# Two groups of tiles from the norm to the dispatch, roots ahead of copies, and row sums tile by tile in a graph-attention and mixture-of-experts kernel

### Which function is being tuned?

```python
def gnn(X, S):                       # X is the layer norm of x, S the adjacency matrix
    R = S + eye(N); R = R / R.sum(-1, keepdims=True)
    Xf = Xa = X; Z = 0
    for n in range(2):
        probs = softmax((Xa @ W1.T @ W2.T) @ (Xa @ W3.T).T)
        A = probs * keep_top_p(probs, 0.9); A = A / A.sum(-1, keepdims=True)
        Xf = R @ Xf;  Xa = A @ Xa
        Z = Z + Xf @ U1[n].T + Xa @ U2[n].T
    return layernorm(X + Z) * ln_g + ln_b

def ffn(x):                          # x is the layer norm of the rows
    logits = x @ Wr + br
    top, idx = top_k(logits, 2); gates = softmax(top)
    for e in range(64):
        y = relu(x @ W1[e] + b1[e]) @ W2[e] + b2[e]
        out = out + combine[:, e:e + 1] * y     # the gate where e was chosen, else 0
    return out

x = x + gnn(layernorm(x), adj)
x = x + ffn(layernorm(x))
```

### What was edited?

The norm, router, ranks, slots and dispatch run in two groups, tiles 0 to 5 and tiles 6 to 10. VectorE takes the norms of both groups first, then the first group's choices, gates and slots, then the second's. The second norm's subtraction and scaling move from VectorE to ScalarE, as one activation with scale and bias for each tile. The router's bias enters as a matmul with one row, and the choices read the logits from PSUM. The ranks' matmuls take the choices and the sums of them as two waits. ScalarE's roots and row copies stand between the last tiles' attention copies. At the start the roots of the first norm are put ahead of the copies of the mixed matrices, and the third bank's transposes behind the first queries. In step 1 VectorE inverts the row sums tile by tile from PSUM, ScalarE scales while it copies, and GpSimd adds tile by tile. GpSimd adds the bias to the residual.

```diff
+FRONT = ((0, 6), (6, T))
...
-            gp.wait_ge(s_rinv, 1)
-            gp.wait_ge(s_rc[0], T)
-            nc.gpsimd.tensor_tensor(a1[:, :, :], a1[:, :, :], rinv[:, :].unsqueeze(2).broadcast_to([P, T, D]), ALU.mult)
-            gp.drain()
-            nc.gpsimd.tensor_tensor(g[:, :, 0:D], g[:, :, 0:D], a1[:, :, :], ALU.add).then_inc(s_s1, 1)
+            for i in range(T):
+                gp.wait_ge(s_rc[0], i + 1)
+                nc.gpsimd.tensor_tensor(g[:, i, 0:D], g[:, i, 0:D], a1[:, i, :], ALU.add).then_inc(s_s1, 1)
...
-            for i in range(T):
+            for i in range(3):
                 add_attention(i)
+            gp.wait_ge(s_xr, 16)
+            gp.wait_ge(s_w, 16 * WEIGHTS)
+            nc.gpsimd.tensor_tensor(xres, xres, bs[:, :].unsqueeze(1).broadcast_to([P, T, D]), ALU.add).then_inc(s_xrb, 1)
+            for i in range(3, T):
+                add_attention(i)
 
             gp.wait_ge(s_zeroed, 16)
 
+            def send(k, i):
+                gp.indirect_dma_start(out=slot_x, out_offset=bass.IndirectOffsetOnAxis(ap=slot_i[:, k, i:i + 1], axis=0),
+                                      in_=sent[:, i, :], in_offset=None, bounds_check=E * CAP - 1, oob_is_err=False).then_inc(s_sent, 16)
+
             def dispatch(r):
-                for k in range(2):
-                    held(gp, s_slot, 2 * r + k + 1)
-                    for i in range(T):
-                        gp.indirect_dma_start(out=slot_x, out_offset=bass.IndirectOffsetOnAxis(ap=slot_i[:, k, i:i + 1], axis=0),
-                                              in_=sent[:, i, :], in_offset=None, bounds_check=E * CAP - 1, oob_is_err=False).then_inc(s_sent, 16)
+                for part, (a, b) in enumerate(FRONT):
+                    if isinstance(r, int):
+                        held(gp, s_slot, part + 1)
+                    elif part == 0:
+                        held(gp, s_slot, r + len(FRONT))
+                    for k in range(2):
+                        for i in range(a, b):
+                            send(k, i)
...
-            for c in range(NB):
+            for c in range(2):
                 pe.wait_ge(s_norm, c + 1)
                 transposed(f0, "x", c)
             pe.wait_ge(s_mixc, 2)
-            for c in range(NB):
-                queries(0, c)
+            queries(0, 0)
+            pe.wait_ge(s_norm, 3)
+            transposed(f0, "x", 2)
+            queries(0, 1)
+            queries(0, 2)
...
+            def rows_transposed(part):
+                a, b = FRONT[part]
+                ob = claim_set("xn", part)
+                for i in range(a, b):
+                    pe.wait_ge(s_xn, i + 1)
+                    nc.tensor.transpose(ob[0:D, (i - a) * P:(i - a + 1) * P], xn[:, i, 0:D], ident).then_inc(s_tp["xn"], 1)
+
+            def router(part):
+                a, b = FRONT[part]
+                ob = set_of("xn", part)[:, 2 * BANK:2 * BANK + (b - a) * E]
+                nc.tensor.matmul(ob, ones[0:1, :], brs[0:1, :].unsqueeze(1).broadcast_to([1, b - a, E]), start=True, stop=False, skip_group_check=True)
+                for i in range(a, b):
+                    pe.wait_ge(s_te["xn"], 2 * part + 1 + (i - a >= BANK // P))
+                    last = nc.tensor.matmul(ob[:, (i - a) * E:(i - a + 1) * E], t_a[:, i * P:(i + 1) * P], wrs[:, :], start=False, stop=True, skip_group_check=True)
+                last.then_inc(s_rl, 1)
+
+            def ranks(part):
+                a, b = FRONT[part]
+                ob = psum[:, 6 + part, 0:(b - a) * E]
+                pe.wait_ge(s_m, part + 1)
+                nc.tensor.matmul(ob, tri, mm[:, a:b, :], start=True, stop=False)
+                pe.wait_ge(s_macc, part + 1)
+                last = nc.tensor.matmul(ob, ones, macc[:, a:b, :], start=False, stop=True)
+                if b == T:
+                    last = nc.tensor.matmul(psum[:, 6 + part, (b - a) * E:(b - a + 1) * E], ones, macc[:, T, :], start=True, stop=True)
+                last.then_inc(s_rk, 1)
+
+            rows_transposed(0)
             attention(1, T - 1)
+            router(0)
             pe.wait_ge(s_part, len(part_turn))
...
+            rows_transposed(1)
+            router(1)
+            ranks(0)
+            ranks(1)
             pe.wait_ge(s_cb, 1)
...
-                nc.scalar.activation(rrow[0:m, i:i + 1], ob[0:m, D:D + 1], ACT.Copy)
-                nc.scalar.activation(a1[0:m, i, :], ob[0:m, 0:D], ACT.Copy).then_inc(s_rc[0], 1)
+                act.wait_ge(s_rinv, i + 1)
+                nc.scalar.activation(a1[0:m, i, :], ob[0:m, 0:D], ACT.Copy, scale=rinv[0:m, i:i + 1]).then_inc(s_rc[0], 1)
...
+            std(1, *BANK_TILES[0])
+            std(2, *BANK_TILES[1])
             act.wait_ge(s_mixed, 1)
             nc.scalar.activation(half_mix, out_of("half_mix")[0:DA, 0:D], ACT.Copy).then_inc(s_mixc, 1)
             act.wait_ge(s_mixed, 2)
             nc.scalar.activation(whole_mix, out_of("whole_mix")[:, 0:D], ACT.Copy).then_inc(s_mixc, 1)
-            for c, (a, b) in enumerate(BANK_TILES):
-                std(c + 1, a, b)
-            for c in range(NB):
-                copy_bank("x", c)
+            copy_bank("x", 0)
+            std(3, *BANK_TILES[2])
+            copy_bank("x", 1)
+            copy_bank("x", 2)
...
+            def rows_normalised(part):
+                act.wait_ge(s_shift, part + 1)
+                for i in range(*FRONT[part]):
+                    nc.scalar.activation(xn[:, i, :], x1[:, i, :], ACT.Identity, scale=rstd[:, i:i + 1], bias=shift[:, i:i + 1]).then_inc(s_xn, 1)
+
+            def rows_copied(part):
+                a, b = FRONT[part]
+                ob = set_of("xn", part)
+                for c, d in ((a, a + BANK // P), (a + BANK // P, b)):
+                    act.wait_ge(s_tp["xn"], d)
+                    nc.scalar.activation(t_a[:, c * P:d * P], ob[:, (c - a) * P:(d - a) * P], ACT.Copy).then_inc(s_te["xn"], 1)
+
+            def gate_exp(part):
+                a, b = FRONT[part]
+                act.wait_ge(s_gd, part + 1)
+                nc.scalar.activation(gexp[:, a:b], gdiff[:, a:b], ACT.Exp).then_inc(s_ge, 1)
+
+            for i in range(T - 2):
                 kept_copy(1, i)
                 if i >= 1:
                     attention_copy(1, i - 1)
+            std(NB + 1, *FRONT[0])
+            kept_copy(1, T - 2)
+            attention_copy(1, T - 3)
+            std(NB + 2, *FRONT[0])
+            kept_copy(1, T - 1)
+            rows_normalised(0)
+            attention_copy(1, T - 2)
+            rows_copied(0)
             attention_copy(1, T - 1)
...
+            std(NB + 3, *FRONT[1])
+            std(NB + 4, *FRONT[1])
+            rows_normalised(1)
+            rows_copied(1)
+            gate_exp(0)
+            gate_exp(1)
...
+            def row_sum(i):
+                m = rows(i)
+                dve.wait_ge(s_r[0], i + 1)
+                V.reciprocal(rinv[0:m, i:i + 1], out_of("r", 0, i)[0:m, D:D + 1]).then_inc(s_rinv, 1)
+
             for i in range(T):
                 maxima(1, i)
+                if i >= 1:
+                    row_sum(i - 1)
             open_bracket(1, 0)
+            row_sum(T - 1)
             bisect(1, 0, 0)
             bisect(1, 0, 1)
-            dve.wait_ge(s_rc[0], T)
-            V.reciprocal(rinv[:, 0:T - 1], rrow[:, 0:T - 1])
-            V.reciprocal(rinv[0:LAST, T - 1:T], rrow[0:LAST, T - 1:T])
-            V.drain().then_inc(s_rinv, 1)
...
+            def x1_of(part):
+                a, b = FRONT[part]
+                for i in range(a, b):
+                    dve.wait_ge(s_added, part_turn["a", 1, i] + 1)
+                    stats_of(hrow, i, i + 1)
+                aggregate(a, b)
+                for i in range(a, b):
+                    V.scalar_tensor_tensor(out=tmp[:, i, :], in0=hrow[:, i, :], scalar=mv[:, i, 0:1], in1=gs[:, :], op0=ALU.subtract, op1=ALU.mult)
+                invert_std(NB + 2 * part + 1, a, b)
+                for i in range(a, b):
+                    V.scalar_tensor_tensor(out=x1[:, i, :], in0=tmp[:, i, :], scalar=rstd[:, i:i + 1], in1=xres[:, i, :], op0=ALU.mult, op1=ALU.add)
+                settle()
+                stats_of(x1, a, b)
+                aggregate(a, b)
+
+            def shift_of(part):
+                a, b = FRONT[part]
+                invert_std(NB + 2 * part + 2, a, b)
+                V.scalar_tensor_tensor(out=shift[:, a:b], in0=mv[:, a:b, 0], scalar=-1.0, in1=rstd[:, a:b], op0=ALU.mult, op1=ALU.mult).then_inc(s_shift, 1)
+
+            def choices(part):
+                a, b = FRONT[part]
+                logits = set_of("xn", part)[:, 2 * BANK:2 * BANK + (b - a) * E].rearrange("p (t e) -> p t e", t=b - a)
+                dve.wait_ge(s_rl, part + 1)
+                for i in range(a, b):
+                    V.max(top[:, i, :], logits[:, i - a, :])
+                settle()
+                V.tensor_tensor(gdiff[:, a:b], top[:, a:b, 1], top[:, a:b, 0], ALU.subtract).then_inc(s_gd, 1)
```

(163 more changed lines are left out.)

### What does the profiler show before the change?

How to read it: one execution, slowest core, us unless ns; L and a number is a source line. 1 busy time by engine, 2 the same in 40 slices (tenths; PEclk the granted TensorE clock), 3 DMA queues, 4 the chain that set the end, 5 groups by cost and what they waited for, 6 DMA issues and landing times. The chain is left out here.

```text
span 493.4 us, 7171 instructions
## 1 busy us (share of the span) xinstructions
PE 320.3 (65%) x2092; PEld 266.0 (54%) x2092; DVE 322.8 (65%) x1481; ACT 146.2 (30%) x349; POOL 114.5 (23%) x137
## 2 busy tenths in 40 slices
PE   1897399879999963199400999532432499999500
PEld 0443378777667751199400999532231289999500
DVE  3688676751999989999996996476541055554203
ACT  2274343533243441021000344311010045555300
POOL 0030000000000000752100013100077347777750
PEclk9999688999999996589855799955655599999855
DMA  9960000000000000000491000000014497730005
GB/s 293 413 264 10 3 1 3 1 3 1 1 2 1 2 1 1 0 1 1 167 421 67 1 1 1 9 0 1 1 39 138 124 266 270 273 105 22 21 14 170
DMA packets 15112, 38.41 MB, mean 78 GB/s; under 512 B 2947, under 2 KB 9718, under 8 KB 12628
## 3 DMA queue, kind: packets, MB, share of 16 engines
q1 hardware_dynamic: 11476, 31.44, 17.2%
q10 hardware_dynamic: 832, 3.56, 3.0%
q0 software_dynamic: 2752, 2.84, 1.9%
HBM read 31.06 MB, written 8.57 MB: 80 GB/s over the span
## 5 line engine op out<-in xcount | busy, mean ns | idle before, releaser
L1042 DVE MAX8 cand<-psum 128x8 f32<-128x26 f32 (+5 forms) x715 | 79.8, 193 | 5.0 <-PE psum L478 4.7
L478 PE MATMUL psum<-t_a,t_q 128*128 128x512 f32 x132 | 54.3, 553 | 6.9 <-ACT probs L688 6.9
L499 PEld LDWEIGHTS psum<-g,adj 128*128 128x128 f32 (+3 forms) x484 | 56.0, 189 | 2.1 <-issue 0.4
L499 PE MATMUL psum<-g,adj 128*128 128x129 f32 (+6 forms) x484 | 56.2, 276 | 0.0
L823 ACT ACTIVATE adj<-psum,probs 128x96 f32<-128x96 f32 x128 | 36.7, 337 | 59.0 <-PE psum L647 58.0
L512 PE MATMUL psum<-cs,probs 128*128 128x128 f32 (+1 forms) x242 | 35.1, 301 | 23.0 <-DVE probs L1136 10.8
L688 ACT ACTIVATE probs<-psum,negmax 128x1354 f32<-128x1354 f32 x22 | 30.6, 1389 | 55.7 <-DVE negmax L1045 55.7
L728 ACT ACTIVATE p_t<-psum 128x1280 f32<-128x1280 f32 x22 | 27.2, 1237 | 61.6 <-PE psum L512 61.6
L512 PEld LDWEIGHTS psum<-cs,probs 128*128 128x128 f32 (+1 forms) x242 | 30.4, 154 | 24.8 <-DVE probs L1129 13.5
L478 PEld LDWEIGHTS psum<-t_a,t_q 128*128 128x128 f32 x132 | 23.7, 190 | 32.5 <-issue 23.4
L404 POOL TENSOR_TENSOR a<-a,rinv 128x1408 f32<-128x1408 f32 x1 | 2.5, 2538 | 164.2 <-DVEq L1193 164.2
(11 more groups left out here) (200 smaller groups left out, 478.5 us busy)
## 6 DMA issues: line engine op xcount, KB each, us to landing
adj<-in_ew SPq DMA_DIRECT2D x14, 1024.0 KB, 7.0
adj<-in_adj_t SPq DMA_DIRECT2D x1, 6770.0 KB
slot_x<-p_t SPq DMA_DIRECT2D x1, 3168.0 KB, 32.1
probs<-slot_x ACTq DMA_DIRECT2D x4, 792.0 KB, 10.2
p_t<-in_ew SPq DMA_DIRECT2D x2, 1024.0 KB
g<-token_y SPq DMA_DIRECT2D x2, 512.0 KB, 4.4
g<-in_x SPq DMA_DIRECT2D x1, 704.0 KB, 4.8
a<-in_x SPq DMA_DIRECT2D x2, 256.0 KB, 4.2
```

The lines of the kernel that those rows point to most:

```text
L478: nc.tensor.matmul(ob[:, c0:c0 + w], t_q[:, i * P:(i + 1) * P], t_a[:, c0:c0 + w], start=True, stop=True).then_inc(s_lg[n], 1)
L499: last = nc.tensor.matmul(ob[0:m, 0:D + 1 - n], adj[0:rows(c), c, i * P:i * P + m], v[0:rows(c), c, :], start=(c == 0), stop=(c == T - 1))
L1042: V.max(cand[:, i, 8 * k:8 * k + 8], ob[:, c0 + w * c // parts:c0 + w * (c + 1) // parts])
```

### What were the times without the change?

| what | value |
|---|---|
| median of 3 runs | 494.7 us |
| profiled execution, its own time | 495.24 us |
| span of the profile | 493.4 us |
| busy TensorE matmul / weight load | 320.3 us / 266.0 us |
| busy VectorE | 322.8 us (65%) |
| busy ScalarE | 146.2 us (30%) |
| busy GpSimd | 114.5 us (23%) |
| granted TensorE clock, mean | 0.823 of full speed |
| 316 to 358 us: VectorE busy, TensorE busy | 29.27 us, 12.31 us |
| 358 to 389 us: GpSimd busy, VectorE busy | 22.74 us, 6.66 us |

### Did it help?

The kernel now needs 4.9% less time.

The changed kernel takes 469.2 us (median of 4 runs, 468.7 to 470.08 us) against 493.56 us before (median of 4 runs). The ratio is 0.9507, with a 95% interval of 0.9466 to 0.9547: 4.9% faster. The profiled execution took 470.08 us, with a span of 468.3 us. The experiments were timed later, each beside 11 runs of the kernel before (medians 495.03 us, and 494.6 us for the last one); one of the eleven behind 495.03 us took 525.93 us at a lower clock and does not enter the ratios.

A forecast was written before the change was run, and what follows sets the result against it. The prediction took the kernel to be bound by a serial front end, mostly on VectorE, with the stores behind it. It summed 20 us (grouping) + 4 us (start) = 24 us, 494.7 - 24 = 470.7 us, predicting 471 us, range 465 to 479 us.

The forecast's parts named there:

- the front end in two groups: Norm to slots split by tiles: first store leaves near 336 us, 22 us earlier, second group's slots hidden behind 12 stores.
- the push of the last attention product: On TensorE, the first group's transposes stand ahead of the last attention product and push it by about 3 us.
- the first group's choices: Ahead of the first store: choices, sums, gates and slots of six tiles take 11 us, about 6/11 of the old stretch.
- The second group's norm: After the last attention product: takes some 6.5 us, ending near 325 us on the old time scale.
- step 1's row sums: Under VectorE's search: small reciprocals cost what one GpSimd pass fewer gives back, about 0.
- the start: ScalarE's square roots ahead of the two matrix copies bring about 4 us, carried through to the end.
- the stores: VectorE's work now overlaps the train of stores and may slow them by 1 to 2 us, leaving 20 us.
- The way to the other side: Blocked ScalarE and TensorE, repeated fixed steps, GpSimd collision, stores slower by half (14 us): 500 us; chance of slower 0.02.

### Why the prediction came close, and which of its steps missed

The forecast was 471 us in a range of 465 to 479 us, and 469.2 us was measured. Its main cause was right, and several of its terms were not. Their errors cancel, so that the total came within 2 us is in part luck.

**The main cause: the front end in two groups.** The kernel is faster because the first store now waits for the slots of six tiles and no longer of eleven, and because the norm of these six runs beside the last attention tiles. The forecast put most of the gain in the stretch from the last attention sum to the first store, and said that the stores would leave behind six tiles' choices instead of eleven's, with the other five hidden behind the first 12 stores. That is what happened: the stretch fell from 42.50 to 19.18 us, 23.3 us of the 25.1 us by which the traced spans differ. Two runs divide it. With all stores held until both groups had their slots, the stretch was 29.45 us and the kernel took 477.99 us, 8.8 us more than the changed one. With the last attention put first, the kernel took 465.05 us, and 474.59 us when the first group's norm also had to wait for all of attention, 9.5 us more. By the stretches these are 10.3 and 9.9 us (the second less 0.8 us by which the norm slows the last attention tile). The 3.2 us that are left of 23.3 us were not tried apart; the merged steps, such as both choices' slots in one set of instructions, fall there.

**Missed: the push of the last attention product.** The forecast gave 3 us for the first group's transposes ahead of the last product on TensorE. The product did start 3.3 us late (309.36 us, where the one ahead of it ended at 306.07 us). What the forecast left out is the clock: TensorE was busy for 1.79 us of the 3.30 us ahead, and the product then ran at a mean clock of 0.60 (levels of 1.2 and 2.4 GHz mixed) and took 4.26 us instead of the 2.46 us that it adds when the last two run back to back. That makes 5.1 us behind the last transposes. Another 0.5 us had gone in the product of the second tile (3.88 us against 3.40 us before, the clock at 0.50 in its first 2 us against 0.68), so that a lead of 6.9 us at VectorE's first masking was 1.3 us at the last sum. ScalarE also idled 2.53 us for the group's variance before it copied the last masked tile. With this tile's attention first in both queues, the kernel took 465.05 us, 4.2 us less, and the first store stood as far behind the last sum as before, so the early place of those norm steps bought nothing there.

**Missed: the first group's choices.** Six tiles' choices, gates and slots were put at 11 us and took 12.47 us (321.30 to 333.77 us). The second group's norm, put at 6.5 us, took 6.4 us (314.59 to 320.97 us). Of the 22 us forecast for the first store from the grouping alone, 17.7 us came (24.6 us less the 6.9 us of lead ahead of it): of the missing 4.3 us, 2.6 us are in the push, 1.5 us here, and the rest between the norm and the choices.

**Missed: step 1's row sums.** The forecast called them neutral. They are worth about 4 us: alone on the kernel before they gave 490.59 us against 495.03 us (2.3 to 5.3 us by the interval), with the first masking 3.8 us earlier. What held VectorE's search up was not the small reciprocals but two GpSimd passes over all 11 tiles. The search instruction takes both its inputs from SBUF and took 2.99 and 3.34 us beside them instead of 0.66 us. Now the additions go tile by tile, nine of the eleven beside VectorE's maxima, which read PSUM alone and kept their pace (4.97 us for 54 instructions, as before). The Trainium skill, "SBUF — State Buffer", section "Who interferes with whom", says that a VectorE instruction with two SBUF inputs contends with a GpSimd instruction that reads SBUF, and that one with at most one such input, outside its two-port modes, doesn't. The traces agree on both, with 0.66 us becoming 2.99 us and 4.97 us staying 4.97 us.

**Missed in size: the start.** The forecast gave 4 us for the square roots ahead of the matrix copies. The start alone gave 491.92 us against 494.6 us (0.9 to 3.6 us by the interval), with the first masking 3.1 us earlier. The roots did leave early (6.37 us instead of 10.58 us); they had stood behind the copies and behind a second ACT_TABLE_LOAD on ScalarE (1.28 us at 9.28 us), which the changed kernel doesn't have. The first query product on TensorE still had 4.1 us of this (12.77 us instead of 16.89 us), but the third bank's transposes came behind it at 14.47 us, and the remaining queries and the logits queued behind those: the first logits came 2.7 us earlier.

**Missed, to the good: the stores.** The forecast took 1 to 2 us off for VectorE's work beside the stores. Single stores were longer (1.25 and 1.68 us against 0.97 us), but that was also so before, where two had 1.66 and 1.47 us: the 22 took 28.12 us, and 28.16 us before.

The sum was 22 - 2 + 4 + 0 = 24 us; the traces have 17.7 us from the groups, nothing lost in the stores, 3.1 us from the start, 3.8 us from step 1 (as the two runs alone divide the 6.9 us) and 0.5 us in the expert stage, whose cause is open: 25.1 us in all.

**The way to the other side** was that the early norm steps would block ScalarE and TensorE, the stores would slow by half and GpSimd's addition would collide with VectorE's masks, to 500 us. The first cost 5.1 us behind the last transposes, and the stores did not slow. The collision is there, and costs nothing. The rows of the changed kernel:

```profile
281.35 2.96 POOL L427 TENSOR_TENSOR g<-g,bs 128x1408 f32<-128x1408 f32 x1
281.51 4.22 DVE L1185 SCALAR_TENSOR_TENSOR probs<-t_a,cut,probs 128x1354 f32<-128x1354 f32 x1
```

One masking took 4.22 us instead of 1.62 us, but TensorE, with 3.66 us for each tile of attention, was already behind VectorE. Its lead over the kernel before was 6.4 us ahead of this masking (third tile's copy, 274.38 us instead of 280.76 us) and still 6.4 us at the last transposes.

### What carries over to other kernels?

Where a serial front end over all tiles feeds a long train of stores from another engine, two groups gain twice: the first group's share of the front end can go beside the stage ahead, and the second group's behind the first stores; the latter holds while its work (10.5 us here, from 332.62 us, where the first group's slots are written, to 343.08 us) is shorter than the first group's stores (16.6 us here, from the first to the thirteenth, at 350.40 us). When the first group's steps are woven into the tail of the stage ahead, put that stage's last tile first in the queues where the two meet, since the second group waits for it (4.2 us here, for ScalarE and TensorE together). Whole-matrix passes on GpSimd beside VectorE instructions with two SBUF inputs cost VectorE about the length of the pass here; cut them into tiles and place them beside instructions that read PSUM alone. That is worth something only where VectorE sets the stage: the same collision beside attention, which TensorE sets, cost nothing.

### What did the runs show of the hardware that was not expected?

- A VectorE instruction with two SBUF inputs was held for about as long as the GpSimd pass beside it: 0.66 us became 2.99 us beside a pass of 2.54 us, and 1.62 us became 4.22 us beside one of 2.96 us. Beside GpSimd's additions of one tile (0.45 us alone) the same search instruction took 0.85 us.
- It goes both ways: in the kernel before, the addition of one tile on GpSimd took 1.82 us at 298.30 us beside VectorE's masking, and 0.45 us when VectorE was idle.
- Behind a short gap the clock was lower: TensorE at full clock was busy for 1.79 of 3.30 us, and its next product of 22 matmuls took 4.26 us. In the kernel with all stores held, whose attention tail is the same, it was busy for 1.93 of 3.44 us, and the product took 4.19 us at 0.61. In the other kernels, without the gap, two such products took 5.08 us back to back. Why the clock fell is read from this order of events alone; no run changed the gap by itself.
